# Two inner sums of a Strassen-Winograd product trade slots, and the software DMA queue is reordered

## The chip, the cores and the metric

One core of a Trainium2 chip runs the whole kernel; the other cores are idle. The metric is device time in microseconds, the median of three runs. A separate profiled execution gives the trace.

## The reference

x has 2048 rows of two layers of 1024 columns and is taken as a 2048 x 2048 matrix. The encoder multiplies it by a 2048 x 4096 matrix, adds a bias and applies relu. The decoder multiplies the result by a 4096 x 2048 matrix and adds a bias:

```
f     = relu(einsum('bld,ldf->bf', x, W_enc) + b_enc)
x_hat = einsum('bf,lfd->bld', f, W_dec) + b_dec
```

All of it is float32.

## The kernel before

**Tiles.** The work is four passes (encoder half 0 and 1, decoder half 0 and 1). A pass multiplies 2 x 2 blocks by the Strassen-Winograd scheme, with 7 products in place of 8. Each of these outer products is again split into 2 x 2 blocks, with 7 inner products. That makes 28 outer products (`u` is 0 to 27), each with 7 positions (`pos` is 0 to 6), 196 inner products in all. In a pass the seven outer products have the names O1, O2, O6, O5, O4, O3, O7, so outer 2, 9, 16 and 23 are the O6 of their passes. An inner product multiplies a 512 x 512 block A by a 512 x 512 block W. It is done in two halves (`c` is 0 or 1) of 24 matmuls each: each factor is split into a rounded part (`a_hi`, `w_hi`, made by ScalarE, L579 and L584) and the rest (`a_lo`, `w_lo`, made by VectorE, L646 and L654), and three of the four cross products are taken. These split halves live in a ring of 3.

**Slots.** An outer product has four blocks of A and four of W: 11, 12, 21, 22. Each is 1 MB (128 partitions x 2048 float32) and lives in one of six slots of `a_raw` or `w_raw`. Outer sums (S1 to S4, T1 to T4) are formed on the way in: SP loads the first term (`load`, L397), ScalarE negates it in place where the recipe says so (`negate`, L617), and POOL adds the second term with an accumulating DMA (`add_term`, L477). Where the sum is wanted again, POOL writes it back to HBM (`keep`, L484). Sides are 0 for A and 1 for W; below, A21 is block 21 of side A, W21 is block 21 of side W.

**Inner sums.** VectorE then forms the inner sums in place. On side A (`sum_a`): S3 = 11 - 21 goes over A21 (L663, position 0, needs the keep of A21 to have landed, since it overwrites it), S2 = 22 - S3 goes into the free slot G (L670, position 1), S1 = S2 + 11 (L675) and S4 = 12 - S2 (L677) at position 2. On side W (`sum_w`): L686 at position 0 (needs W12 and W22, and the keep of W12), L691 at position 1, L696 and L698 at position 3. `A_OF` and `W_OF` say which slot each position multiplies. Position 1 multiplies A12 by W21, both as loaded.

**Order.** Each engine runs an order written out by hand, in steps; a step is one inner product, and every engine is in order.

- SP at step `pos` 0 loads A11, W11, W12 of the next outer `v`, at 3 loads A21, A12, W22, at 4 loads A22, W21. It also copies first terms of later passes' sums in HBM (`copy_pre`, L411) and stores finished blocks (L406).
- ScalarE makes the splits, evacuates some PSUM tiles (L595), applies bias and relu (L606, L608), and negates by the table `NEG_AT`: each entry is a half step of the outer before, and an odd half step lies between the two halves of a step's splits.
- VectorE at each step does `a_lo`, `w_lo`, `a_lo`, then `sum_a`, then the second `w_lo`, then `sum_w`, then the evacuation of the step before (L723).
- POOL has one software DMA queue. At each step it first issues `add_pre` (L511: second terms of later passes' sums, HBM to HBM), then its list by `pos`, which the diff shows, then `store_onto` (L504). A POOL instruction that waits holds all that follow.

```
if step < PRODUCTS:
    u, pos = divmod(step, POSITIONS)
    make_lo_a(step, 0)
    make_lo_w(step, 0)
    make_lo_a(step, 1)
    sum_a(u, pos)
    make_lo_w(step, 1)
    sum_w(u, pos)
if step > 0 and not BY_ACT[step - 1]:
    evacuate(step - 1)
```

Of the kernel before, what the change touches and what calls it, by code (L numbers as in the profile page):

```python
# [34 lines left out]
POSITIONS = 7  # L35
FRESH_BANK = [True, True, False, True, False, False, False]

A_OF = ["11", "12", "G", "21", "11", "22", "12"]
W_OF = ["11", "21", "11", "12", "11", "21", "22"]

SUB_OF = ["11", "11", "21", "22", "22", "21", "12"]
# [69 lines left out]
def slots_of():  # L111

    a, w = [], []
    now = {"11": 0, "12": 1, "21": 2, "22": 3, "G": 4, "spare": 5}
    for u in range(OUTERS):
        a.append(now)
        now = {"11": now["spare"], "21": now["G"], "12": now["21"], "22": now["11"], "G": now["22"], "spare": now["12"]}
    now = {"11": 0, "21": 1, "12": 2, "22": 3, "spare0": 4, "spare1": 5}
    for u in range(OUTERS):
        w.append(now)  # L120
        now = {"11": now["spare0"], "12": now["spare1"], "22": now["12"], "21": now["11"], "spare0": now["22"], "spare1": now["21"]}
    return a, w
# [7 lines left out]
def counts():  # L130

    first, terms_before, terms, kept, kept_before = {}, {}, {}, {}, {}
    for side, slots in ((0, A_SLOTS), (1, W_SLOTS)):
        loads, adds, keeps = [0] * slots, [0] * slots, [0] * slots
        for u in range(OUTERS):
# [14 lines left out]


NEG_AT = {(0, "11"): (-1, 2), (1, "11"): (-1, 3), (1, "12"): (-1, 4), (0, "21"): (-1, 6),
          (0, "12"): (-1, 8), (1, "22"): (-1, 9), (0, "22"): (-1, 11), (1, "21"): (-1, 12)}
NEG_ORDER = sorted(((u + NEG_AT[side, b][0]) * 2 * POSITIONS + NEG_AT[side, b][1], list(NEG_AT).index((side, b)), u, side, b)
                   for u in range(OUTERS) for side, b in NEG_AT if recipe(u, side)[1][1])
NEG_COUNT = {(u, side, b): i + 1 for i, (_, _, u, side, b) in enumerate(NEG_ORDER)}
# [79 lines left out]
def build(nc, xT, w_enc, b_enc, w_dec, b_dec, out):  # L236
    f32, f32r = mybir.dt.float32, mybir.dt.float32r
    ALU, ACT = mybir.AluOpType, mybir.ActivationFunctionType
# [8 lines left out]
    with ExitStack() as ctx:  # L247
# [3 lines left out]
        def sem(name):  # L251
            return ctx.enter_context(nc.semaphore(name))
# [24 lines left out]
        a_summed = sem("a_summed")  # L277
# [22 lines left out]
        def chunks(u, pos):  # L300

            return 2 * (u * POSITIONS + pos + 1)
# [4 lines left out]
        def wait_loaded(eng, side, u, b):  # L307
            i = SLOT[side][u][b]
            eng.wait_ge(loaded[side][i], FIRST[side, u, b])
            if recipe(u, side)[1][2]:  # L310
                eng.wait_ge(term_added[side][i], TERMS[side, u, b])
# [9 lines left out]
        def wait_kept(eng, side, u, b):  # L321
            if is_kept(u, side):
                eng.wait_ge(kept[side][SLOT[side][u][b]], KEPT[side, u, b])
# [140 lines left out]
        @block.gpsimd  # L464
        def _(pool):
            def add_term(u, side, b):

                if u >= OUTERS or not recipe(u, side)[1][2]:
                    return
                _, (_, negate, (term,)) = recipe(u, side)  # L470
                s = SLOT[side][u][b]
                wait_source(pool, u, side, term, b)
                if negate:
                    pool.wait_ge(negated, NEG_COUNT[u, side, b])
                else:
                    pool.wait_ge(loaded[side][s], FIRST[side, u, b])
                pool.dma_start(raw[side][:, s, :], source(u, side, term, b), accum_op=ALU.add).then_inc(term_added[side][s], 16)  # L477

            def keep(u, side, b):
                if u >= OUTERS or not is_kept(u, side):  # L480
                    return
                name = OUTER[u % len(OUTER)][side]
                wait_loaded(pool, side, u, b)
                pool.dma_start(source(u, side, name, b), slot(side, u, b)).then_inc(kept[side][SLOT[side][u][b]], 16)  # L484

            def add_buffers(u, s):

                m = main_buffer(u)
                q = u * POSITIONS + LAST_PART[s]
                wait_evac(pool, q, PAIRS - 1)  # L490
                pool.dma_start(part(1 - m, s), part(m, s), accum_op=ALU.add).then_inc(added[1 - m][s], 16)

            def add_spilled(u, s):
                m = main_buffer(u)
                i, j = AT[s]
                pool.wait_ge(added[1 - m][s], ADDED[u, 1 - m, s])
                wait_stored(pool, m, s, STORED[of_outer(u, O4), m, s])
                pool.dma_start(part(m, s), spilled[u // len(OUTER), i, j, :, :], accum_op=ALU.add).then_inc(added[m][s], 16)

            def store_onto(u, how, b, c, s):  # L500

                wait_complete(pool, u, b, s)
                wait_stored(pool, UNDER[u, c, s][0], s, UNDER[u, c, s][1])
                pool.dma_start(result(u, c, s), part(b, s), accum_op=ALU.add).then_inc(final_stored[b][s], 16)  # L504

            def add_pre(p, side, b):
                to, terms = pre_terms(p, side, b)
                more = source(p * len(OUTER), side, terms[1], b)
                wait_source(pool, p * len(OUTER), side, terms[1], b)
                pool.wait_ge(pre_copied[side][b], 16 * (PRE_PASSES[side].index(p) + 1))  # L510
                pool.dma_start(to, more, accum_op=ALU.add, max_dma_last_dim=4 * COLS).then_inc(pre_added[side][b], 16)  # L511

            for step in range(STEPS):
                u, pos = divmod(step, POSITIONS)
                v = u + 1
                for p, side, b in PRE_AT.get(step - 2, []):
                    add_pre(p, side, b)
                q = step - 1
                w, sub = q // POSITIONS, SUB_OF[q % POSITIONS]
                if 0 <= q < PRODUCTS and LAST_PART[sub] == q % POSITIONS and what(w)[0][0] == "enc" and w % len(OUTER) == O7:  # L520
                    add_buffers(w, sub)
                if pos == 1:
                    add_term(v, 0, "11")
                    add_term(v, 1, "11")
                if pos == 2:
                    add_term(v, 1, "12")
                if pos == 3:
                    keep(v, 0, "11")
                    keep(v, 1, "11")
                    add_term(v, 0, "21")  # L530
                if pos == 4:
                    keep(v, 1, "12")
                    add_term(v, 0, "12")
                if pos == 5:
                    add_term(v, 1, "22")
                    keep(v, 0, "21")
                    add_term(v, 0, "22")
                if pos == 6:
                    add_term(v, 1, "21")
                    keep(v, 0, "12")  # L540
                    keep(v, 1, "22")
                if pos == 0 and u > 0:
                    keep(u, 0, "22")
                if pos == 1 and u > 0:
                    keep(u, 1, "21")
                q = step - 3
                w, sub = q // POSITIONS, SUB_OF[q % POSITIONS]
                if 0 <= q < PRODUCTS and LAST_PART[sub] == q % POSITIONS and what(w)[0][0] == "enc" and w % len(OUTER) == O7:
                    add_spilled(w, sub)
                for job in OUTPUT_AT.get(step, []):  # L550
                    if job[1] == ONTO:
                        store_onto(*job)

        @block.scalar
        def _(act):
            def wait_operand_a(u, pos):
                if pos in (0, 1, 5):
                    wait_loaded(act, 0, u, A_OF[pos])
                else:
# [79 lines left out]
        def _(dve):  # L639
# [16 lines left out]
            def sum_a(u, pos):  # L656
                a11, a12, a21, a22 = (slot(0, u, b) for b in A_BLOCKS)
                g = raw[0][:, A_SLOT[u]["G"], :]
                made = SUMS_EACH * u
                if pos == (0 if u > 0 else 1):  # L660
                    wait_loaded(dve, 0, u, "21")
                    wait_kept(dve, 0, u, "21")
                    dve.tensor_tensor(a21, a11, a21, ALU.subtract).then_inc(a_summed, 1)  # L663
                if pos == 1:
                    wait_loaded(dve, 0, u, "22")
                    if u > 0:
                        wait_kept(dve, 0, u - 1, "22")
                        dve.wait_ge(a_split, chunks(u - 1, 5))
                    dve.wait_ge(a_summed, made + S3)
                    dve.tensor_tensor(g, a22, a21, ALU.subtract).then_inc(a_summed, 1)  # L670
                if pos == 2:
                    wait_kept(dve, 0, u, "11")
                    dve.wait_ge(a_summed, made + S2)
                    dve.wait_ge(a_split, chunks(u, 1))
                    dve.tensor_tensor(a11, g, a11, ALU.add).then_inc(a_summed, 1)  # L675
                    wait_kept(dve, 0, u, "12")
                    dve.tensor_tensor(a12, a12, g, ALU.subtract).then_inc(a_summed, 1)  # L677

            def sum_w(u, pos):
                b11, b21, b12, b22 = (slot(1, u, b) for b in W_BLOCKS)  # L680
# [44 lines left out]
            for step in range(PRODUCTS + 1):  # L725
                if step < PRODUCTS:
                    u, pos = divmod(step, POSITIONS)
# [69 lines left out]
```

## Time and profile before

| what | value |
|---|---|
| median of 3 runs | 2208.82 us (2208.11 to 2210.19) |
| the profiled execution | 2215.02 us |
| its span in the trace | 2213.2 us |
| TensorE busy | 2148.8 us, 97% |
| VectorE busy | 1779.4 us, 80% |
| ScalarE busy | 1140.4 us, 52% |
| mean granted TensorE clock | 0.988 |
| q0, software queue (POOL) | 220.21 MB, 45.4% of 16 engines |
| q1, hardware queue (SP) | 326.13 MB, 37.5% of 16 engines |

Times in the rows are microseconds from the start of the span, so they belong to the profiled execution. A row of a timeline gives start, duration, engine and line, what is written from what, and in brackets the idle time of that engine just before it and what ended that idle time. A row of a table of stretches gives the stretch, its length, the busy time and number of instructions of PE (TensorE's matmuls), PEld (its weight loads), DVE (VectorE), ACT (ScalarE) and POOL, then the granted clock (1.00 is 2.4 GHz, 0.50 is 1.2 GHz), the share of DMA engines busy, and GB/s.

### The profile page before, as it was taken

The page shows a single profiled execution, that of the slowest core. Times are in us where ns is not written, and L with a number is a line of the kernel's source. Part 1 is how long each engine was busy: PE and PEld are TensorE (multiplying, and loading weights), DVE is VectorE, ACT ScalarE, POOL GpSimd, SP SyncE. Part 2 cuts the span into 40 slices and gives each one's busy share as a digit, 9 for nine tenths or more (in the row PEclk, how much of TensorE's full clock was granted, in tenths as well). Part 3 has the DMA queues.
Part 4 walks back from the last instruction along what each step waited for, and adds up shares of the span by engine and source line. Part 5 has one row for each costly group of instructions (what it writes and reads, how often), then busy time and mean ns, then how long its engine had stood idle before and what let it go on. Part 6 is the DMA issues. An engine that isn't in the chain of part 4 may idle for free.

```text
span 2213.2 us, 23172 instructions
## 1 busy us (share of the span) xinstructions
PE 2148.8 (97%) x9408; PEld 1775.9 (80%) x9408; DVE 1779.4 (80%) x1344; ACT 1140.4 (52%) x1123; POOL 171.2 (8%) x214
## 2 busy tenths in 40 slices
PE   7996999999999979999999999999999999999998
PEld 6885888888888868888888878888888877888886
DVE  7776889888778958988787788889777868888985
ACT  4563444565755535345575644556544444444542
POOL 0110000010100001000000101000000010000110
PEclk9998999999999989999999999999999999999999
DMA  9999656998998989688695998868876599688986
GB/s 338 306 308 280 193 155 194 296 296 280 282 322 256 313 267 252 196 252 270 190 293 171 320 336 239 269 199 252 258 216 183 144 313 284 160 220 223 241 207 147
DMA packets 73579, 548.90 MB, mean 248 GB/s; under 512 B 8769, under 2 KB 8769, under 8 KB 10305
## 3 DMA queue, kind: packets, MB, share of 16 engines
q0 software_dynamic: 30240, 220.21, 45.4%
q1 hardware_dynamic: 42656, 326.13, 37.5%
q8 instruction: 75, 1.23, 0.2%
q10 hardware_dynamic: 576, 1.07, 0.2%
q14 instruction: 32, 0.25, 0.0%
HBM read 408.97 MB, written 188.74 MB: 270 GB/s over the span
## 4 chain that ended last, share of the span: by engine, by line
PE 89%; DMA 6%; issue 2%; DVE 2%; ACT 0%; SPq 0%; DVEq 0%; POOLq 0%
PE ps L764 30%; PE ps L766 30%; PE ps L765 30%; DMA a_raw<-xT 1%; DMA a_raw<-x_sum 1%; DMA f_sum<-a_raw 1%; DMA x_sum<-a_raw 1%; DMA a_raw<-f_sum 1%; DMA a_raw<-f_raw 0%; DVE w_lo L654 0%; DVE a_raw L677 0%; DVE a_lo L646 0%; DVE w_raw L691 0%; DVE quarter L723 0%; ACT a_raw L617 0%
## 5 line engine op out<-in xcount | busy, mean ns | idle before, releaser
L764 PE MATMUL ps<-a_hi,w_hi 128*128 128x512 f32 x3136 | 1227.1, 391 | 54.3 <-issue 27.4
L765 PE MATMUL ps<-a_lo,w_hi 128*128 128x512 f32 x3136 | 1225.3, 391 | 0.0
L766 PE MATMUL ps<-a_hi,w_lo 128*128 128x512 f32 x3136 | 1225.0, 391 | 0.0
L579 ACT ACTIVATE a_hi<-a_raw 128x1024 fp32r<-128x1024 f32 x392 | 415.0, 1059 | 740.4 <-PE ps L766 721.1
L764 PEld LDWEIGHTS ps<-a_hi,w_hi 128*128 128x128 f32 x3136 | 592.3, 189 | 180.1 <-issue 57.2
L646 DVE TENSOR_TENSOR a_lo<-a_raw,a_hi 128x1024 fp32r<-128x1024 f32 x392 | 477.3, 1218 | 311.4 <-ACT a_hi L579 311.4
L766 PEld LDWEIGHTS ps<-a_hi,w_lo 128*128 128x128 f32 x3136 | 592.0, 189 | 123.7
L765 PEld LDWEIGHTS ps<-a_lo,w_hi 128*128 128x128 f32 x3136 | 592.5, 189 | 123.0
L654 DVE TENSOR_TENSOR w_lo<-w_raw,w_hi 128x1024 fp32r<-128x1024 f32 x392 | 477.0, 1217 | 34.4 <-ACT w_hi L584 34.4
L584 ACT ACTIVATE w_hi<-w_raw 128x1024 fp32r<-128x1024 f32 x392 | 410.4, 1047 | 181.7 <-DMA w_raw<-w_pre 52.7
L723 DVE TENSOR_TENSOR quarter<-ps,quarter 128x1024 f32<-128x1024 f32 x328 | 389.5, 1215 | 42.4 <-PE ps L766 42.4
L617 ACT ACTIVATE w_raw<-w_raw 128x2048 f32<-128x2048 f32 x64 | 121.9, 1904 | 21.3 <-DMA w_raw<-w_enc 8.9
L595 ACT ACTIVATE quarter<-ps 128x1024 f32<-128x1024 f32 x62 | 63.7, 1028 | 71.7 <-PE ps L766 71.6
L663 DVE TENSOR_TENSOR a_raw<-a_raw 128x2048 f32<-128x2048 f32 x28 | 64.0, 2284 | 26.9 <-DMA x_sum<-a_raw 19.7
L617 ACT ACTIVATE a_raw<-a_raw 128x2048 f32<-128x2048 f32 x36 | 68.5, 1904 | 28.8 <-DMA a_raw<-f_raw 20.0
L606 ACT ACTIVATE quarter<-quarter,b_enc_cols 128x512 f32<-128x512 f32 x128 | 81.5, 709 | 1.4 <-DMA quarter<-spilled 1.4
L686 DVE TENSOR_TENSOR w_raw<-w_raw 128x2048 f32<-128x2048 f32 x28 | 63.9, 2283 | 1.8 <-DMA w_raw<-w_enc 1.8
L698 DVE TENSOR_TENSOR w_raw<-w_raw 128x2048 f32<-128x2048 f32 x28 | 64.2, 2293 | 1.0
L670 DVE TENSOR_TENSOR a_raw<-a_raw 128x2048 f32<-128x2048 f32 x28 | 63.9, 2282 | 1.2 <-DMA a_raw<-xT 1.2
L691 DVE TENSOR_TENSOR w_raw<-w_raw 128x2048 f32<-128x2048 f32 x28 | 63.9, 2282 | 0.0
L677 DVE TENSOR_TENSOR a_raw<-a_raw 128x2048 f32<-128x2048 f32 x28 | 63.9, 2282 | 0.0
L675 DVE TENSOR_TENSOR a_raw<-a_raw 128x2048 f32<-128x2048 f32 x28 | 63.9, 2281 | 0.0
(26 smaller groups left out, 284.4 us busy)
## 6 DMA issues: line engine op xcount, KB each, us to landing
w_raw<-w_dec SPq DMA_DIRECT2D x48, 1024.0 KB, 13.1
w_raw<-w_enc SPq DMA_DIRECT2D x47, 1024.0 KB, 13.9
a_raw<-f_raw SPq DMA_DIRECT2D x40, 1024.0 KB, 8.5
f_raw<-quarter SPq DMA_DIRECT2D x32, 1024.0 KB, 14.1
a_raw<-xT SPq DMA_DIRECT2D x31, 1024.0 KB, 11.5
x_hat<-quarter POOLq DMA_DIRECT2D x30, 1024.0 KB, 14.9
a_raw<-x_sum SPq DMA_DIRECT2D x24, 1024.0 KB, 8.8
w_raw<-w_enc POOLq DMA_DIRECT2D x24, 1024.0 KB, 13.0
```

The source lines that it names most:

```text
L579: act.activation(a_hi[:, r, :], slot(0, u, A_OF[pos])[:, cols], ACT.Copy).then_inc(a_hi_made, 1)
L584: act.activation(w_hi[:, r, :], slot(1, u, W_OF[pos])[:, cols], ACT.Copy).then_inc(w_hi_made, 1)
L606: act.activation(tile, tile, ACT.Relu, bias=b_enc_cols[:, at:at + 1]).then_inc(finished, 1)
L617: act.activation(slot(side, u, b), slot(side, u, b), ACT.Copy, scale=-1.0).then_inc(negated, 1)
L646: dve.tensor_tensor(a_lo[:, r, :], slot(0, u, A_OF[pos])[:, cols], a_hi[:, r, :].bitcast(f32), ALU.subtract).then_inc(a_split, 1)
L654: dve.tensor_tensor(w_lo[:, r, :], slot(1, u, W_OF[pos])[:, cols], w_hi[:, r, :].bitcast(f32), ALU.subtract).then_inc(w_split, 1)
L663: dve.tensor_tensor(a21, a11, a21, ALU.subtract).then_inc(a_summed, 1)
L698: dve.tensor_tensor(b11, b22, b11, ALU.subtract).then_inc(w_summed, 1)
L723: dve.tensor_tensor(part(to, s)[:, cols], ps[q % 2 * PAIRS + n][:, :], part(before, s)[:, cols], ALU.add).then_inc(dve_evacs, 1)
L764: pe.matmul(bank, w_hi[:, r, w], a_hi[:, r, x], start=start, stop=False, skip_group_check=True)
L765: pe.matmul(bank, w_hi[:, r, w], a_lo[:, r, x], start=False, stop=False, skip_group_check=True)
L766: last = pe.matmul(bank, w_lo[:, r, w], a_hi[:, r, x], start=False, stop=stop, skip_group_check=True)
```

## The change

Three edits. Nothing is added or taken away in arithmetic.

1. S3 now goes into G and S2 over A21, with `A_OF`, the rotation of slots and the waits to match. S3 at position 0 no longer waits for the keep of A21; S2 at position 1 does. SP's order of loads stays as it is: A21 of the next outer now comes into the slot that held S2, A12 into the one that held S3.
2. POOL issues the addition into A12 ahead of the keep of W12 (position 4); the additions into A22 and W21 ahead of the keep of A21 (position 5; W21 was at position 6, behind that step's `add_pre`); and the keep of W21 at position 0 in place of position 1.
3. The negation of A22 moves from half step 11 to 10, that of W21 from 12 to 11.

```diff
-A_OF = ["11", "12", "G", "21", "11", "22", "12"]
+A_OF = ["11", "12", "21", "G", "11", "22", "12"]
...
-        now = {"11": now["spare"], "21": now["G"], "12": now["21"], "22": now["11"], "G": now["22"], "spare": now["12"]}
+        now = {"11": now["spare"], "21": now["21"], "12": now["G"], "22": now["11"], "G": now["22"], "spare": now["12"]}
...
-          (0, "12"): (-1, 8), (1, "22"): (-1, 9), (0, "22"): (-1, 11), (1, "21"): (-1, 12)}
+          (0, "12"): (-1, 8), (1, "22"): (-1, 9), (0, "22"): (-1, 10), (1, "21"): (-1, 11)}
...
                 if pos == 4:
+                    add_term(v, 0, "12")
                     keep(v, 1, "12")
-                    add_term(v, 0, "12")
                 if pos == 5:
                     add_term(v, 1, "22")
+                    add_term(v, 0, "22")
+                    add_term(v, 1, "21")
                     keep(v, 0, "21")
-                    add_term(v, 0, "22")
                 if pos == 6:
-                    add_term(v, 1, "21")
                     keep(v, 0, "12")
                     keep(v, 1, "22")
                 if pos == 0 and u > 0:
                     keep(u, 0, "22")
-                if pos == 1 and u > 0:
                     keep(u, 1, "21")
...
                 if pos == (0 if u > 0 else 1):
                     wait_loaded(dve, 0, u, "21")
-                    wait_kept(dve, 0, u, "21")
-                    dve.tensor_tensor(a21, a11, a21, ALU.subtract).then_inc(a_summed, 1)
-                if pos == 1:
-                    wait_loaded(dve, 0, u, "22")
                     if u > 0:
                         wait_kept(dve, 0, u - 1, "22")
                         dve.wait_ge(a_split, chunks(u - 1, 5))
+                    dve.tensor_tensor(g, a11, a21, ALU.subtract).then_inc(a_summed, 1)
+                if pos == 1:
+                    wait_loaded(dve, 0, u, "22")
+                    wait_kept(dve, 0, u, "21")
                     dve.wait_ge(a_summed, made + S3)
-                    dve.tensor_tensor(g, a22, a21, ALU.subtract).then_inc(a_summed, 1)
+                    dve.tensor_tensor(a21, a22, g, ALU.subtract).then_inc(a_summed, 1)
                 if pos == 2:
                     wait_kept(dve, 0, u, "11")
                     dve.wait_ge(a_summed, made + S2)
                     dve.wait_ge(a_split, chunks(u, 1))
-                    dve.tensor_tensor(a11, g, a11, ALU.add).then_inc(a_summed, 1)
+                    dve.tensor_tensor(a11, a21, a11, ALU.add).then_inc(a_summed, 1)
                     wait_kept(dve, 0, u, "12")
-                    dve.tensor_tensor(a12, a12, g, ALU.subtract).then_inc(a_summed, 1)
+                    dve.tensor_tensor(a12, a12, a21, ALU.subtract).then_inc(a_summed, 1)
```

## Rows read from the trace of the kernel before

**Rows 1.** Stretches: outer 4, 2, 10, 16, 23, and 5.4 us after a stall.
```profile
342.70:418.80 76.10, 76.10 (x337) 63.06 (x336) 65.73 (x51) 35.72 (x32) 5.69 (x8) 1.00 0.75 231
167.20:266.50 99.30, 80.81 (x337) 65.96 (x337) 68.85 (x52) 37.94 (x36) 5.69 (x8) 0.90 0.81 251
799.60:891.40 91.80, 79.00 (x338) 64.86 (x338) 65.94 (x51) 35.36 (x32) 6.09 (x7) 0.93 0.90 248
1272.20:1356.00 83.80, 78.63 (x338) 64.66 (x337) 67.79 (x52) 37.82 (x36) 7.19 (x9) 0.96 1.02 323
1812.90:1898.30 85.40, 79.30 (x338) 64.81 (x337) 68.81 (x52) 35.36 (x32) 6.33 (x8) 0.96 0.93 265
823.50:828.90 5.40, 5.40 (x13) 4.24 (x14) 5.40 (x4) 1.58 (x2) 0.00 (x0) 0.50 0.10 20
```

**Rows 2.** Timeline of TensorE: the first matmul of position 1 in outers 10 and 16.
```profile
823.49 0.77 PE L764 MATMUL ps<-a_hi,w_hi 128*128 128x512 f32 x1 [12.80 <-issue]
...
1288.39 0.76 PE L764 MATMUL ps<-a_hi,w_hi 128*128 128x512 f32 x1 [5.17 <-issue]
```

**Rows 3.** Timeline of VectorE in outer 4, and TensorE's matmul that uses L654's result.
```profile
350.89 2.28 DVE L670 TENSOR_TENSOR a_raw<-a_raw 128x2048 f32<-128x2048 f32 x1
...
366.51 1.21 DVE L654 TENSOR_TENSOR w_lo<-w_raw,w_hi 128x1024 fp32r<-128x1024 f32 x1
...
369.89 0.39 PE L764 MATMUL ps<-a_hi,w_hi 128*128 128x512 f32 x1
```

**Rows 4.** Timelines of ScalarE, POOL and VectorE, end of outer 9 and start of 10.
```profile
785.45 1.90 ACT L617 ACTIVATE w_raw<-w_raw 128x2048 f32<-128x2048 f32 x1
...
787.86 0.83 POOL L511 DMA_DIRECT2D w_pre<-w_dec  x1 [7.91 <-DMA w_pre<-w_dec]
788.39 1.21 POOL L477 DMA_DIRECT2D w_raw<-w_enc  x1
...
801.90 2.29 DVE L686 TENSOR_TENSOR w_raw<-w_raw 128x2048 f32<-128x2048 f32 x1 [1.84 <-DMA w_raw<-w_enc]
...
821.07 1.06 ACT L584 ACTIVATE w_hi<-w_raw 128x1024 fp32r<-128x1024 f32 x1 [20.16 <-DMA w_raw<-w_enc]
```

**Rows 5.** Timelines of POOL, VectorE and ScalarE, start of outer 16.
```profile
1266.77 0.56 POOL L484 DMA_DIRECT2D w_sum<-w_raw  x1 [2.45 <-DMA w_raw<-w_pre]
...
1271.15 2.29 DVE L663 TENSOR_TENSOR a_raw<-a_raw 128x2048 f32<-128x2048 f32 x1 [1.89 <-DMA f_sum<-a_raw]
...
1278.97 0.53 POOL L484 DMA_DIRECT2D f_sum<-a_raw  x1 [11.64 <-DMA a_raw<-f_sum]
...
1285.98 1.06 ACT L584 ACTIVATE w_hi<-w_raw 128x1024 fp32r<-128x1024 f32 x1 [12.53 <-DMA w_raw<-w_pre]
```

**Rows 6.** The same around the start of outer 23.
```profile
1815.30 2.29 DVE L663 TENSOR_TENSOR a_raw<-a_raw 128x2048 f32<-128x2048 f32 x1 [5.31 <-DMA f_sum<-a_raw]
...
1823.18 0.55 POOL L484 DMA_DIRECT2D f_sum<-a_raw  x1 [10.72 <-DMA a_raw<-f_sum]
...
1827.92 1.06 ACT L584 ACTIVATE w_hi<-w_raw 128x1024 fp32r<-128x1024 f32 x1 [13.75 <-DMA w_raw<-w_pre]
```

**Rows 7.** The DMA queues from 1825 to 1828 us (packets, MB, share of 16 engines).
```profile
q0 software_dynamic: 140, 1.02, 95.8%
```

**Rows 8.** The same three engines around the start of outer 2.
```profile
179.58 0.55 POOL L484 DMA_DIRECT2D w_sum<-w_raw  x1 [6.87 <-DMA w_raw<-w_pre]
...
184.05 2.29 DVE L663 TENSOR_TENSOR a_raw<-a_raw 128x2048 f32<-128x2048 f32 x1 [19.73 <-DMA x_sum<-a_raw]
...
195.98 1.06 ACT L584 ACTIVATE w_hi<-w_raw 128x1024 fp32r<-128x1024 f32 x1 [23.22 <-DMA w_raw<-w_pre]
```

**Rows 9.** VectorE, ScalarE, TensorE around the latest negation of W21 (for outer 27).
```profile
2112.87 1.22 DVE L654 TENSOR_TENSOR w_lo<-w_raw,w_hi 128x1024 fp32r<-128x1024 f32 x1
...
2113.45 1.92 ACT L617 ACTIVATE w_raw<-w_raw 128x2048 f32<-128x2048 f32 x1 [0.81 <-DMA w_raw<-w_dec]
...
2121.31 0.39 PE L764 MATMUL ps<-a_hi,w_hi 128*128 128x512 f32 x1
```

## The prediction

> **What bounds the kernel now.** TensorE does, nearly everywhere. I first cut the span into its 28 outer products. An outer without a stall takes 76.16 us with TensorE busy throughout (76.10 in the row, cut a little short) [rows 1]. 23 outers look like that; outer 0 carries the start-up, which the change leaves alone. Only outers 2, 10, 16 and 23 are longer: 99.3, 91.8, 83.8 and 85.4 us, so 23.1, 15.6, 7.6 and 9.2 above a clean one [rows 1]. These 55.5 us are all that the change can win. In each the last gap lies before the first matmul of position 1, which multiplies by W21. In outers 10 and 16 that matmul starts at 823.49 and 1288.39 [rows 2], 2.4 us after the row in which ScalarE had waited for the addition into W21 to land [rows 4, 5]. The same wait stands in outers 23 and 2 [rows 6, 8]. Outer 2 has a gap before this one as well: VectorE waited 19.73 us at L663 for the keep of A21 [rows 8].
>
> After a gap TensorE also runs at the lower clock: 13 matmuls in 5.4 us at a granted clock of 0.50, where 24 would fit at 1.00 [rows 1]. A long gap so costs about 2.7 us more.
>
> **How software transfers queue.** In outer 16 the landings follow each other: W22 at 1266.1 (each landing is some 0.1 ahead of a ScalarE or VectorE row that waited for it, 0.5 ahead of a POOL row), the keep of A21 at 1271.0, A22 at 1278.5, W21 at 1285.9 [rows 5]. So POOL's transfers land in the order of issue, an addition 7.4 us after the one before it, a keep 4.9. POOL runs well ahead of them, so only their order sets the landing. In outer 23 A22 follows the keep by 7.4 us, but W21 follows A22 by only 5.2 [rows 6], and in the last 3 us of that the software queue alone moves data [rows 7]. I read from this: an addition alone takes 5.0 us, a keep alone 2.6, and each 1 MB of SP's queue that takes turns with them adds 2.4 to 2.6.
>
> **The price of a late VectorE.** In a clean outer L670 starts 8.2 us after the outer (350.89 against 342.7), and VectorE runs without a gap until the last `w_lo` of position 2 ends at 367.72, 2.2 us before its matmul at 369.89 [rows 3]. So if L670 starts D later than that, TensorE loses D less 2.2. If W21 lands T after the outer's start, TensorE can start position 1 at T + 2.5 (clean: two halves of 5.44 in, at 10.9), and L670 comes at T + 3.45. The outer then loses the larger of T - 6.95 and T - 8.4 plus the clock's 2.7, if the clock falls. If the keep of A21, which L670 now needs, lands at K, the loss is at least K - 10.3. Check on outer 23 before: T is 1827.8 less 1812.9, 14.9, giving 8.0 and 9.2; measured 9.2.
>
> **The change, part by part.**
>
> *Outer 10, POOL's order.* No keep stands here. The addition into W21 was issued at 788.39, right behind `add_pre` at 787.86, which had waited 7.91 us for its copy; the negation of W21 had run from 785.45 to 787.35 [rows 4]. Now the addition belongs to position 5 and is first. W22's landed at 801.8 [rows 4]; W21's follows 7.4 us later, at 809.2 in place of 821.0, and `add_pre`, whose sum only a later pass reads, comes after. T is 9.6, the loss 2.7 in place of 15.6 (a gap of 1.2 should leave the clock up): **12.9 us won**. Bounds: from 801.8 to 821.0 are 19.2 us for two transfers, so one may have taken 11.8. If that is W21's own price wherever it stands, T is 14.0, the loss 8.3, and 7.3 is won; if VectorE costs nothing, the loss is 1.2 and 14.4 is won. I take 7.4, the spacing of rows 5.
>
> *Outer 16.* W21 no longer stands behind the keep of A21: 1285.9 less 4.9 is 1281.0, T 8.8, loss 1.9. The keep now comes last, at 1285.9, K 13.7, loss 3.4. That replaces 7.6: **4.2 won**. Bounds 1 (the clock falls too) and 5.8 (the keep costs nothing). The keep of W12 moves behind the addition into A12, but still ahead of W22's, so it lands by about 1259, 13 us before the outer whose first step needs it: nothing.
>
> *Outer 23.* SP's loads ran beside all of it until about 1825, and they will again, so only the keep's lone 2.6 us moves from before W21 to behind it: 1825.2, T 12.3. The keep ends at 1827.8, K 14.9, loss 4.6. By W21 the loss is 5.4, or 6.6 if the clock falls after a gap of 3.9. I take 6.0: **3.2 won**, bounds 0 and 4.6.
>
> *Outer 2.* S3 no longer waits 19.73 us [rows 8]. But position 1 still needs W21. From W22's landing at 179.0 to W21's at 195.9 [rows 8] are 16.9 us: a keep and two additions alone (12.6) and 4.3 of SP's. With the keep last and SP's share as it was, W21 lands 2.6 sooner, at 193.3, T 26.1: loss 19.2, with the clock 20.4. The keep at 195.9 gives 18.4. One long gap stands where two were: **2.7 won**, bounds 0 and 5.
>
> *The negations.* ScalarE does the same work earlier and may now wait for the loads of A22 and W21. It is 52% busy, and the splits behind the negation are ready early: `w_lo` of position 6 ends at 2114.1, its matmul is at 2121.3 [rows 9], 7.2 us of cover. Zero unless loads come much later (rival three). *The keep of W21* comes one step earlier; its reader, L696 at position 3, has then more room. *S3 into G* waits for the keep of the last outer's A22, issued a whole outer before. VectorE's instructions are as many and as long as before. SP's loads keep order and waits; the additions now precede the keeps beside them, within the same totals.
>
> The sum is 12.9 + 4.2 + 3.2 + 2.7 = 23.0 us. Against the profiled execution, 2215.0 (span 2213.2), that makes 2192.0. The median of the runs lies 6.2 us below that execution, presumably with shorter stalls; since before and after should shift alike, I subtract from the median: 2208.8 - 23.0 = **2186**.
>
> The Trainium skill ("DMA: Bandwidth & Descriptors", anatomy of one DMA) gives the moving part of a transfer as bytes over 436e9 per second, by our arithmetic 2.4 us for a keep of 1 MB, an estimate from that page. By it outer 16's W21 would come 2.4 us sooner, not 4.9, the outer would lose 4.4, and the sum would be 22.0. The trace shows 4.9 between those landings [rows 5], and I count with that.
>
> **The rivals.**
>
> *One: the wait for the keep of A21 only moves.* It now holds L670, and all of VectorE behind it. Were the keeps to land 4 to 5 us later than worked out, outers 2, 16 and 23 would win nothing and outer 10, which keeps nothing, still 12.9: 2196. For it: the keep goes behind two additions. Against: L670 comes 11 us after L663.
>
> *Two: W21 costs 11.8 in outer 10.* That outer then wins 7.3: 2191.6. For it: the 19.2 us for two transfers. Against: nowhere in outers 16 and 23 does an addition take over 7.5.
>
> *Three, the slower side: ScalarE stalls on the load of W21.* The negation now stands between the two halves of position 6, and the `hi` of the second half waits behind it, then `lo`, then TensorE. It decides when the load lands over 2.5 us later than outer 27's, the latest (2113.4, and 7.2 us of cover count from 2110.6, where `hi` would start undelayed, less 1.9 for the negation: 2115.9) [rows 9]. Six outers negate both A22 and W21 (2, 6, 16, 20, 23, 27). For over 0.2% slower each must lose (23 + 4.4)/6, 4.6 us, so loads must land some 7 us later. Then 2214. Against: nothing adds that much work ahead of SP's loads.
>
> *Four: no difference.* Order does not set landings, and W21 lands as late as before, with the last of its group: 2208.
>
> **How the numbers follow.** Forecast 0.62, rival one 0.14, rival two 0.13, three 0.04, four 0.05, more than all bounds 0.02. The bounds together give 8.3 to 29.8 us won, so 2179 to 2200.5; rivals one and two lie inside. I leave out the corner where every term is at its worst: **2178 to 2199**. A difference of 0.2%, 4.4 us, is about what can be told from none. Faster 0.90, within 0.06, slower 0.04.
>
> **What would show it.** Outer 10 at about 79 us, 16 at 79.6, 23 at 82.2, 2 at 96.6; L670, not L663, waiting for the keep in outers 2, 16 and 23; ScalarE's wait for W21 in outer 10 ending at about 809. I am wrong if outer 10 stays over 84 us, if clean outers leave 76.16, or if new gaps stand before position 6.

## The result and the profile after

The changed kernel takes 2184.1 us (median of 5 runs, 2182.8 to 2186.1) against 2208.8 before (5 runs, 2207.6 to 2211.5): a ratio of 0.9888, 95% interval 0.9877 to 0.9898. That is 24.7 us faster; 2186 was forecast.

First the stretches of the profile after, in the columns of [rows 1]: outer 4, then outers 2, 10, 16 and 23.

```profile
337.10:413.30 76.20, 76.20 (x338) 63.10 (x337) 65.83 (x51) 35.61 (x32) 5.68 (x8) 1.00 0.73 230
167.30:260.90 93.60, 78.88 (x337) 64.75 (x336) 66.05 (x51) 37.70 (x36) 5.09 (x7) 0.91 0.87 275
794.10:870.20 76.10, 76.10 (x337) 63.03 (x336) 65.63 (x51) 35.25 (x32) 6.03 (x7) 1.00 1.02 284
1251.00:1330.00 79.00, 76.97 (x337) 62.84 (x336) 65.78 (x51) 37.59 (x36) 7.13 (x9) 1.00 1.02 338
1787.00:1867.40 80.40, 77.22 (x337) 62.75 (x336) 65.74 (x51) 35.13 (x32) 6.39 (x8) 1.00 1.00 303
```

All other outers keep their 76.16 us. Outer 10 has become clean, with the clock at 1.00 throughout. Outers 16 and 23 also keep the full clock (0.96 before). Only outer 2 still sees the lower one.

Against [rows 1], outers 2, 10, 16 and 23 lose 17.4, 0, 2.8 and 4.3 us in place of 23.1, 15.6, 7.6 and 9.2. That is 24.5 in place of 55.5. The rest of the span is 2157.9 after and 2157.7 before, so these four stalls account for the whole difference of the two traces' spans, 30.8 us, within 0.2. Why the two profiled executions differ by more than the medians do is taken up with the first experiment.

Next the timelines of the profile after. In outer 10, ScalarE's wait for W21 and VectorE's start of S2 (now L669):

```profile
799.87 1.06 ACT L583 ACTIVATE w_hi<-w_raw 128x1024 fp32r<-128x1024 f32 x1 [4.54 <-DMA w_raw<-w_enc]
...
803.24 2.29 DVE L669 TENSOR_TENSOR a_raw<-a_raw 128x2048 f32<-128x2048 f32 x1
```

W21 landed 5.7 us after the outer's start at 794.1, where it took 21.4 before [rows 4]. S2 starts at +9.2 in place of the clean +8.2, one microsecond late, inside the 2.2 of slack.

In outer 16, the same two and the first matmuls of the two halves of position 2; then S2 in outer 23:

```profile
1258.95 1.06 ACT L583 ACTIVATE w_hi<-w_raw 128x1024 fp32r<-128x1024 f32 x1 [6.66 <-DMA w_raw<-w_pre]
...
1263.96 2.29 DVE L669 TENSOR_TENSOR a_raw<-a_raw 128x2048 f32<-128x2048 f32 x1 [1.56 <-DMA f_sum<-a_raw]
...
1274.23 0.47 PE L763 MATMUL ps<-a_hi,w_hi 128*128 128x512 f32 x1 [1.00 <-issue]
...
1280.95 0.47 PE L763 MATMUL ps<-a_hi,w_hi 128*128 128x512 f32 x1 [1.00 <-DVE w_lo L653]
...
1801.37 2.29 DVE L669 TENSOR_TENSOR a_raw<-a_raw 128x2048 f32<-128x2048 f32 x1 [1.51 <-DMA f_sum<-a_raw]
```

The wait for the keep of A21 has moved from L663 [rows 5, 6] to L669, as the edit says. In outer 16 W21 is in time (+7.8) and TensorE starts position 1 without a gap. The keep lands at +12.8 and S2 is 4.7 us late. Of that 2.8 reach TensorE: two idle spells of 1.00 us stand there, and the rest lies in its busy time, 76.97 us where a clean outer has 76.10 to 76.20.

In outer 2: VectorE's wait for W22, ScalarE's for W21, TensorE's gap, and S2:

```profile
175.94 2.29 DVE L685 TENSOR_TENSOR w_raw<-w_raw 128x2048 f32<-128x2048 f32 x1 [8.20 <-DMA w_raw<-w_pre]
...
190.67 1.06 ACT L583 ACTIVATE w_hi<-w_raw 128x1024 fp32r<-128x1024 f32 x1 [22.09 <-DMA w_raw<-w_pre]
...
193.09 0.77 PE L763 MATMUL ps<-a_hi,w_hi 128*128 128x512 f32 x1 [14.72 <-DVE w_lo L653]
...
194.77 2.29 DVE L669 TENSOR_TENSOR a_raw<-a_raw 128x2048 f32<-128x2048 f32 x1 [0.65 <-DMA x_sum<-a_raw]
```

One long gap stands where two were [rows 8]. The 19.73 us at L663 are gone, but W21 still lands 23.3 us into the outer. The keep is only 0.65 us behind.

### The profile page after: what moved, and what is told of

Same layout as the page of the kernel before. It is cut to its first block, busy times and chain, and to the rows that moved or that the text cites. A ratio compares the mean times of both kernels' runs of the same rounds, so it can differ in the third digit from the quotient of the medians.

```text
span 2182.4 us, 23183 instructions
## 1 busy us (share of the span) xinstructions
PE 2139.5 (98%) x9408; PEld 1768.1 (81%) x9408; DVE 1778.9 (82%) x1344; ACT 1139.2 (52%) x1123; POOL 171.3 (8%) x214
## 4 chain that ended last, share of the span: by engine, by line
PE 88%; DMA 6%; DVE 4%; issue 1%; ACT 0%; SPq 0%; DVEq 0%; POOL 0%; POOLq 0%; ACTq 0%
PE ps L763 29%; PE ps L764 29%; PE ps L765 29%; DMA w_raw<-w_pre 2%; DMA a_raw<-xT 1%; DMA f_sum<-a_raw 1%; DVE w_lo L653 1%; DMA w_raw<-w_dec 1%; DMA w_raw<-w_enc 1%; DVE a_lo L645 1%; DVE quarter L722 1%; DVE a_raw L676 1%; DVE w_raw L690 1%; DVE a_raw L674 0%; ACT w_raw L616 0%
## 5 line engine op out<-in xcount | busy, mean ns | idle before, releaser
L685 DVE TENSOR_TENSOR w_raw<-w_raw 128x2048 f32<-128x2048 f32 x28 | 64.0, 2285 | 8.2 <-DMA w_raw<-w_pre 8.2
L669 DVE TENSOR_TENSOR a_raw<-a_raw 128x2048 f32<-128x2048 f32 x28 | 64.0, 2287 | 6.1 <-DMA f_sum<-a_raw 3.1
L697 DVE TENSOR_TENSOR w_raw<-w_raw 128x2048 f32<-128x2048 f32 x28 | 64.2, 2292 | 1.0
L695 DVE TENSOR_TENSOR w_raw<-w_raw 128x2048 f32<-128x2048 f32 x28 | 64.1, 2289 | 0.0
L676 DVE TENSOR_TENSOR a_raw<-a_raw 128x2048 f32<-128x2048 f32 x28 | 64.0, 2288 | 0.0
L690 DVE TENSOR_TENSOR w_raw<-w_raw 128x2048 f32<-128x2048 f32 x28 | 64.0, 2286 | 0.0
L674 DVE TENSOR_TENSOR a_raw<-a_raw 128x2048 f32<-128x2048 f32 x28 | 64.0, 2287 | 0.0
## 6 DMA issues: line engine op xcount, KB each, us to landing
w_raw<-w_dec SPq DMA_DIRECT2D x48, 1024.0 KB, 13.7
f_raw<-quarter SPq DMA_DIRECT2D x32, 1024.0 KB, 13.1
a_raw<-xT SPq DMA_DIRECT2D x31, 1024.0 KB, 11.3
x_hat<-quarter POOLq DMA_DIRECT2D x30, 1024.0 KB, 14.4
```

Source lines behind the costliest of these rows:

```text
L676: dve.tensor_tensor(a12, a12, a21, ALU.subtract).then_inc(a_summed, 1)
L690: dve.tensor_tensor(b11, b12, b11, ALU.add).then_inc(w_summed, 1)
```

## The experiments

Below, "T" is again the landing of W21 and "K" that of the keep of A21, both counted from the start of the outer; a time with a sign, as +7.8, is counted from there too. "Loss" is an outer's time over 76.16 us.

### The kernel before once more

No edit.

> The kernel before, unchanged, profiled once more. The changed kernel's profiled execution agrees with its own runs (2184.2 against a median of 2184.1), the one of before lay 6.2 us above its runs. If that execution was merely a slow one, this profile should come near 2209 and the four stalls should sum to some 49 us, not 55.5; then the changed kernel won 24.7 us, of which outers 2, 10, 16 and 23 take less than the profiles' difference of 30.8 says. If recording itself costs the old order 6 us, this profile shows 2215 and 55.5 us again.

This execution took 2209.0 us, its span is 2207.2. Its stretches for outers 2, 10, 16 and 23:

```profile
167.30:264.60 97.30, 80.83 (x338) 65.84 (x337) 68.92 (x52) 37.69 (x36) 5.69 (x8) 0.91 0.83 256
797.70:886.00 88.30, 78.40 (x337) 64.47 (x336) 65.82 (x51) 35.37 (x32) 6.08 (x7) 0.94 0.93 259
1266.80:1349.90 83.10, 78.84 (x338) 64.73 (x338) 67.02 (x52) 37.81 (x36) 7.20 (x9) 0.96 1.02 326
1806.80:1892.20 85.40, 79.34 (x337) 64.84 (x337) 68.96 (x52) 35.36 (x32) 6.33 (x8) 0.96 0.92 266
```

The losses are 21.1, 12.2, 6.9 and 9.2, together 49.4. The execution that the prediction was worked out from was a long one of its kind, by 6.1 us, most of it in outers 10 and 2. This profiled execution lies among the unprofiled ones, so recording costs nothing that shows. Against this profile the change won 3.7, 12.2, 4.1 and 4.9 us, together 24.9; the medians differ by 24.7.

### Only the slots

```diff
 # as the changed kernel, but POOL's list and NEG_AT as before
```

> Only S3 and S2 trade slots; POOL's order and the negations stay as before. Theory (the landing of W21 sets the stall, and POOL's order sets that landing): W21 lands where it did, so outers 10, 16, 23 lose 15.6, 7.6 and 9.2 as before and outer 2 loses one long stall in place of two, about 23; time within 2 us of before. Rival (VectorE's wait for the keep of A21 at L663 was the stall): outers 2 and 23, perhaps 16, get 5 to 20 us shorter, 2190 to 2200.

2209.2 us, ratio 0.9998 (0.9989 to 1.0006): no difference. Outers 2, 10, 16 and 23 lose 22.1, 12.7, 6.9 and 7.8, together 49.5, against 49.4 in the profile just above. VectorE's waits at L663 are gone from the trace. In outer 2 the first matmul of position 1 has an idle spell of 18.98 us before it:

```profile
197.30 0.77 PE L764 MATMUL ps<-a_hi,w_hi 128*128 128x512 f32 x1 [18.98 <-DVE w_lo L654]
```

In the profile of before just above, two gaps stood there and the second ended at 197.53. Two waits became one, and W21 ends it at the same moment. The rival, that the 18 to 20 us at L663 were themselves worth something, falls.

### Only POOL's order

```diff
 # as the kernel before, but POOL's list as in the changed one
```

> Only POOL's order changes; S3 still overwrites A21 at position 0, and the negations stay. Theory: outer 10 keeps nothing, so it is clean (76.2, 15.6 won). In outers 2, 16 and 23 the keep of A21 now lands last of its group and S3 waits for it one position too early: L663 comes at +13 to +29 in place of -3, a loss of that lateness less about 2.2, so near 14 in outer 16, 15 in outer 23 and 28 in outer 2, in all about 57 against 55.5 before: no faster than before to within 5 us, 2205 to 2215. Rival (the order alone carries the gain): 2184 to 2190.

2227.6 us, ratio 1.0082 (1.0069 to 1.0096): slower by 17.5 us than the runs of before beside it, and slower than I expected. Outer 10 is clean, as expected. Outers 2, 16 and 23 lose 28.7, 13.8 and 17.2; expected were 28, 14 and 15. What I had not seen is outer 6, which loses 8.7. It keeps A21 too; its keep had landed 8.5 us ahead of the outer, and now lands behind the additions, past the time at which S3 wants it. VectorE's waits for keeps, summed over this trace, at the line of S3 (us in total, number of waits, the longest):

```profile
DVE a_raw L662 <- DMA x_sum<-a_raw: 42.0, 2, 30.6
DVE a_raw L662 <- DMA f_sum<-a_raw: 34.6, 2, 19.0
```

So POOL's whole order is worth nothing without the slots, except in outer 10, and the slots are worth nothing without the order.

### One addition, one position earlier

```diff
                 if pos == 5:
                     add_term(v, 1, "22")
                     keep(v, 0, "21")
                     add_term(v, 0, "22")
+                    add_term(v, 1, "21")
                 if pos == 6:
-                    add_term(v, 1, "21")
```

> One line of the kernel before: the addition into W21 goes from position 6 to the end of position 5, behind the keep of A21 and the addition into A22, but ahead of the next step's add_pre. Theory: only outer 10 has an add_pre there; it becomes clean (at most 1 us over 76.2) and 14 to 16 us are won, while outers 2, 16 and 23 stay as they were: 2193 to 2195. Rival two of the prediction (W21 costs 11.8 us in outer 10 wherever it stands): outer 10 still loses about 8, 2201.

2199.6 us, ratio 0.9954 (0.9941 to 0.9966): 10 us from moving one line past `add_pre`. Outers 2, 16 and 23 stay at 22.7, 7.0 and 9.0. Outer 10 falls to a loss of 2.1, so the time came out 5 us above my figure: part of that is that less was lost in outer 10 to begin with (12.2, not 15.6), and part that it did not become clean. POOL's timeline shows the new order, and ScalarE's wait for W21 ends at 807.98, T 8.8:

```profile
777.41 1.19 POOL L477 DMA_DIRECT2D w_raw<-w_enc  x1
787.27 0.87 POOL L477 DMA_DIRECT2D w_raw<-w_enc  x1 [8.67 <-ACT w_raw L617]
787.82 1.19 POOL L511 DMA_DIRECT2D w_pre<-w_dec  x1
...
807.98 1.06 ACT L584 ACTIVATE w_hi<-w_raw 128x1024 fp32r<-128x1024 f32 x1 [7.59 <-DMA w_raw<-w_enc]
```

W21 lands 7.5 us after W22 (800.4 and 807.9). The 11.8 of rival two belonged to its place behind `add_pre`, not to the addition: `add_pre`, which now comes behind W21, takes 9.6 us here (it lands at 817.5), and in the changed kernel the transfer that comes third, from 807.2 to 818.5, takes 11.3. The trace of before shows what is special about this stretch. From 807 to 820 us SP's queue moved 3.09 MB, 2.1 MB of it in packets of 64 KB, of which each held a DMA engine for about 2.5 us; a packet of an addition (8 KB) held one for 0.63. Whichever transfer stands in line then is late. That these packets are the reason is argued from the trace; no run took them away.

### Without the earlier negations

```diff
-          (0, "12"): (-1, 8), (1, "22"): (-1, 9), (0, "22"): (-1, 10), (1, "21"): (-1, 11)}
+          (0, "12"): (-1, 8), (1, "22"): (-1, 9), (0, "22"): (-1, 11), (1, "21"): (-1, 12)}
```

> The changed kernel with the negations of A22 and W21 back at half steps 11 and 12. Theory (the queue is full, so only order counts, and in outer 10 the negation ended before add_pre could start even in the kernel before): no difference from the changed kernel beyond 2 us, 2183 to 2187. Rival (the earlier negation is what gets the addition into W21 in early): outers 2, 10, 16 and 23 lose 2 to 3 us each, 2192 to 2196.

2187.0 us, ratio 0.9898 (0.9884 to 0.9911). The interval overlaps the changed kernel's (0.9877 to 0.9898). Losses are 19.1, 0, 2.3 and 4.7. So the negations are worth nothing that these runs can show. Up to 3 us is left open: the medians differ by 2.9, and W21 landed 2.1 us later in outer 2 and 2.0 later in outer 23. But W22's landing in outer 2 moved by as much between versions with the same order of POOL (+7.3 to +10.5).

### The keep of A21 between the additions

```diff
                     add_term(v, 0, "22")
-                    add_term(v, 1, "21")
                     keep(v, 0, "21")
+                    add_term(v, 1, "21")
```

> The changed kernel with the keep of A21 one place further ahead in POOL's order, between the additions into A22 and W21. Theory: W21 lands later by the keep's 2.6 to 4.9 us, so outers 16 and 23 lose 5.8 to 8.5 each in place of 2.8 and 4.3, outer 2 about 21 in place of 17.4: about 10 us slower than the changed kernel, 2192 to 2196. Rival one of the prediction (the wait for the keep of A21 at position 1 is what now costs most): the keep lands 7 us sooner, and outers 16 and 23 get shorter, 2178 to 2182.

2195.9 us, ratio 0.9942 (0.9930 to 0.9955), inside the theory's figure. Outers 2, 16 and 23 lose 21.8, 5.7 and 8.8. In outer 16 W21 now ends ScalarE's wait at 1267.74, and TensorE idles 3.83 us before position 1:

```profile
1267.74 1.06 ACT L583 ACTIVATE w_hi<-w_raw 128x1024 fp32r<-128x1024 f32 x1 [11.19 <-DMA w_raw<-w_pre]
...
1270.15 0.47 PE L763 MATMUL ps<-a_hi,w_hi 128*128 128x512 f32 x1 [3.83 <-issue]
```

T went from 7.8 to 12.4 in outer 16, from 23.3 to 27.9 in outer 2 and from 9.3 to 14.4 in outer 23: 4.6 to 5.1 us for one keep ahead of it. Rival one's reading, that the keep's own lateness is the larger cost, falls here: the keep came 5 to 8 us sooner and the kernel got 12 us slower.

### Two small exchanges undone, then one of them

```diff
                 if pos == 4:
-                    add_term(v, 0, "12")
                     keep(v, 1, "12")
+                    add_term(v, 0, "12")
...
                 if pos == 0 and u > 0:
                     keep(u, 0, "22")
+                if pos == 1 and u > 0:
                     keep(u, 1, "21")
```

> The changed kernel with the two smaller exchanges of POOL's order undone: the keep of W12 again ahead of the addition into A12, the keep of W21 again at position 1. Theory: in outer 10 the keep of outer 9's W21 again stands among the transfers of outer 10, W22 lands 3 us later and W21 at about 8.8 in place of 5.7, so this outer loses about 2 us (as with the one-line edit of before) and the others stay: 2185 to 2188. If these two exchanges do nothing, 2184; if the one at position 4 matters for the stalls, outers 16 and 23 change too.

2195.3 us, ratio 0.9936 (0.9924 to 0.9949): 11 us slower than the changed kernel where I expected 1 to 4. Outer 10 lost 1.6, as expected, but outers 16 and 23 lost 5.9 and 11.5. New gaps of 3.4 and 3.1 us stood before position 4. Next, only the second exchange was undone:

```diff
                 if pos == 0 and u > 0:
                     keep(u, 0, "22")
+                if pos == 1 and u > 0:
                     keep(u, 1, "21")
```

> The changed kernel with only the keep of W21 back at position 1, behind the additions into the next outer's A11 and W11. It splits the run that undid two exchanges. Theory (POOL stands still in the addition into W11 until ScalarE has negated it, and the keep of W21 behind it lands at +40, where L695 wants it at +35): the stall before position 4 in outers 16 and 23 comes back, 3.5 us each and the clock's share, and outer 10 loses 1 to 2; 2193 to 2196. If the exchange of the keep of W12 and the addition into A12 was the cause, 2184.

2199.0 us, ratio 0.9946 (0.9934 to 0.9959); on the same chip the changed kernel took 2183.9. So putting the keep of W21 back is enough for the whole loss. Outers 2, 10, 16 and 23 lose 19.6, 2.1, 8.3 and 9.8. In outer 16, POOL, VectorE and TensorE:

```profile
1275.89 0.88 POOL L477 DMA_DIRECT2D w_raw<-w_dec  x1 [20.30 <-ACT w_raw L617]
1276.46 0.86 POOL L484 DMA_DIRECT2D w_sum<-w_raw  x1
...
1295.13 2.29 DVE L696 TENSOR_TENSOR w_raw<-w_raw 128x2048 f32<-128x2048 f32 x1 [4.42 <-DMA w_sum<-w_raw]
...
1304.38 0.77 PE L764 MATMUL ps<-a_hi,w_hi 128*128 128x512 f32 x1 [3.72 <-DVE w_lo L654]
```

POOL stands still for 20.30 us in the addition into the next outer's W11, until ScalarE has negated that block. The keep of W21, in the queue behind it, is issued at 1276.46, 14.6 us after W21 itself had landed at 1261.9. It lands at +39.9 and holds L696. In the kernel before this chain was hidden by the stalls ahead of it: the keep landed at +40.2 there too, but everything else was 7 to 9 us late. The changed kernel issues this keep ahead of the block, and there it lands at +33.5:

```profile
1259.39 0.53 POOL L484 DMA_DIRECT2D w_sum<-w_raw  x1 [6.91 <-DMA w_raw<-w_pre]
```

With both exchanges undone the kernel was no slower than with this one alone (2195.3 and 2199.0, intervals overlapping), so the exchange at position 4 wins nothing that these runs show.

### Keeps moved further back

```diff
                 if pos == 3:
-                    keep(v, 0, "11")
-                    keep(v, 1, "11")
                     add_term(v, 0, "21")
...
                     add_term(v, 1, "21")
+                    keep(v, 1, "11")
                     keep(v, 0, "21")
+                    keep(v, 0, "11")
```

> The changed kernel with the keeps of A11 and W11 (issued at position 3, ahead of four additions) moved behind the addition into W21: then W11, A21, A11. Theory: W21 lands two keeps (5 to 10 us) sooner, while W11's keep is wanted at +11.5, A21's at +8.2 and A11's at +19.4. Outer 16 should be clean, outer 23 within 2 us of clean, outer 2 lose about 12 in place of 17.4: 10 to 14 us faster, 2170 to 2175. Rival (the keep of A21, now behind one more keep, holds L669 as long as before): at most outer 2 gains, 2180 to 2184.

2180.3 us, ratio 0.9864 (0.9849 to 0.9879): 4 us better than the changed kernel, not 10 to 14. W21 came at +13.2, +4.0 and +3.5 in outers 2, 16 and 23. The keep of A21 landed at +23.1, +14.0 and +13.0; in the changed kernel it was +27.3, +12.8 and +14.2. The losses are 13.1, 4.3 and 3.1, and outer 17 lost 1.4. The rival held: once W21 is in time, the keep sets the loss.

Next the same with another order of the three keeps; the edit is against the version just above:

```diff
+                    keep(v, 0, "21")
                     keep(v, 1, "11")
-                    keep(v, 0, "21")
                     keep(v, 0, "11")
```

> As the version with late keeps, but among the keeps behind the addition into W21 that of A21 comes first, then W11, then A11. Theory (in that version the keep of A21, landing at +13 to +14 in outers 16 and 23, set their loss of 3 to 4): it now lands one keep sooner, near +9, and outers 16 and 23 lose at most 1; in outer 2 the keep of W11, wanted by L690, comes last and the loss is about 9. In all about 10 of stalls: 2170 to 2174. Rival (W11's keep simply takes its place as the late one, behind L690): outers 16 and 23 lose 3 again, 2178 to 2181.

2178.6 us, ratio 0.9855 (0.9840 to 0.9870). The keep of A21 lands at +9.9 and +10.1 in outers 16 and 23, as expected, and outer 2 loses 7.8. But outers 16 and 23 lose 4.6 and 6.8, and the time is the one that the rival gave. In outer 16 VectorE now waits for three keeps in turn, those of A21, W11 and A12:

```profile
1251.49 2.29 DVE L669 TENSOR_TENSOR a_raw<-a_raw 128x2048 f32<-128x2048 f32 x1 [1.63 <-DMA f_sum<-a_raw]
...
1256.24 2.29 DVE L690 TENSOR_TENSOR w_raw<-w_raw 128x2048 f32<-128x2048 f32 x1 [1.33 <-DMA w_sum<-w_raw]
...
1267.86 2.29 DVE L676 TENSOR_TENSOR a_raw<-a_raw 128x2048 f32<-128x2048 f32 x1 [1.46 <-DMA f_sum<-a_raw]
```

The keep of A12 lands at +26.5, and S4 (L676), which starts at +21.6 in a clean outer, starts right then. In outer 23 the gaps stand before the second halves of positions 2, 5 and 6.

Last, only one keep is moved; the edit is against the changed kernel:

```diff
                 if pos == 3:
-                    keep(v, 0, "11")
                     keep(v, 1, "11")
...
                     keep(v, 0, "21")
+                    keep(v, 0, "11")
```

> The changed kernel with only the keep of A11 moved, from position 3 to behind the keep of A21. Theory: W21 and the keep of A21 both land one keep (2.6 to 4.9 us) sooner, so W21 at about +3 to +5 and the keep at +8 to +10 in outers 16 and 23, which become clean to within 1 us; outer 2 loses 12 to 13 in place of 17.4. About 13 of stalls against 24.5: 2171 to 2175. Rival (the order of additions is already good enough and outer 17 or 24 fills up instead): 2180 to 2184.

2175.6 us (4 runs, 2173.0 to 2180.3), ratio 0.9847 (0.9834 to 0.9861). This is the lowest median, though the interval overlaps that of the version above. Beside the changed kernel on the same chip (below), it is some 8 us faster. Its profiled execution, with a span of 2178.5, was the slowest of the four. In it outer 2 loses 10.8, outer 16 2.1, outer 17 0.7 and outer 23 7.2. The largest gap left in outer 23 stands before the second half of position 6:

```profile
1850.99 1.92 ACT L616 ACTIVATE w_raw<-w_raw 128x2048 f32<-128x2048 f32 x1 [8.45 <-DMA w_raw<-w_dec]
...
1856.39 0.47 PE L763 MATMUL ps<-a_hi,w_hi 128*128 128x512 f32 x1 [2.99 <-DVE w_lo L653]
```

This is the mechanism of rival three, in outer 24's W21: SP's load of it lands 12.6 us ahead of the outer, ScalarE waits 8.45 us for it in the negation, and the `hi` behind it comes too late. The version above has the same gap (2.59 us). Why the load is so late no run isolates.

### The changed kernel once more

No edit.

> The changed kernel once more, beside the three above on one chip, as their reference: 2182 to 2186 by every theory, with the losses of outers 2, 16 and 23 within 2 us of 17.4, 2.8 and 4.3 and outer 10 clean.

2183.9 us, ratio 0.9883 (0.9869 to 0.9896). The losses are 17.1, 0, 2.9 and 4.5.

## Why the prediction was right, and where not

**What bounds it: right.** The four stalls are the whole difference. Span less stalls is 2157.7, 2157.8 and 2157.9 us in the profile used, the second one of before and the one after.

**W21's landing, set by POOL's order: right, and shown.** The slots alone won nothing. One addition ahead of `add_pre` won 10 us. One keep put back ahead of W21 cost 12.

**The price of a late VectorE: right to 0.4 us.** In outer 16 after, K is 12.8: K less 10.3 gives 2.5, measured 2.8. In outer 23, K is 14.2: 3.9, measured 4.3. In outer 2, T less 8.4 is 14.9, and with the clock's 2.7 it is 17.6; measured 17.4.

**The terms.** Forecast and measured, in us:

| outer | loss forecast | loss after | won, forecast | won, against the profile used | won, against the second profile |
|---|---|---|---|---|---|
| 10 | 2.7 | 0 | 12.9 | 15.6 | 12.2 |
| 16 | 3.4 | 2.8 | 4.2 | 4.8 | 4.1 |
| 23 | 6.0 | 4.3 | 3.2 | 4.9 | 4.9 |
| 2 | 20.4 | 17.4 | 2.7 | 5.7 | 3.7 |
| sum | 32.5 | 24.5 | 23.0 | 31.0 | 24.9 |

Each loss was put too high, since the transfers came sooner than worked out: T was 5.7, 7.8, 9.3 and 23.3 where 9.6, 8.8, 12.3 and 26.1 were forecast, and K, which sets the losses of outers 16 and 23, was 12.8 and 14.2 where 13.7 and 14.9 were. The step that failed in outer 10 is the landing of W22 that it starts from, "W22's landed at 801.8". The 7.4 held (792.4 and 799.8), but W22 itself came at -1.7 in place of +2.2. With the keep of W21 back at position 1 it comes at +1.3 and T is 8.8. So the exchange that I priced at nothing, moving outer 9's keep of W21 out of outer 10's queue, is worth 3 us there. In outer 23, likewise, W22 came 3 us sooner (-5.6 in place of -2.6), while the 2.6 between the two orders held. No run isolates why; with both small exchanges undone it came at -3.3, with that of the keep of W21 alone at -5.2, so the exchange at position 4 may be a part of it. In outer 2 W22 came 2 to 3 us sooner and varies by as much between versions. By the prediction's own figures the lower bound in outer 16 should have been 1.5, not 1 (7.6 less 3.4 and 2.7).

**The keep of W21: the step that missed.** It "comes one step earlier; its reader, L696 at position 3, has then more room", and was costed at zero. It costs nothing, but I did not ask what would be late next. Once the stalls at position 1 shrink, a keep landing at +40 is late for L695 at +35. Without this exchange the change would have won 10 us, not 25 (2199.0 against 2183.9 and 2209.4). That is what the one line past `add_pre` wins by itself (2199.6). So the slots and the rest of the order brought nothing on top of that line until this keep was moved as well. What the one line and this keep would give together, with the slots left as they were, no run shows. The late keep (+40.2 in outer 16) was in the trace before.

**The base: wrong, and it made up for the terms.** That "before and after should shift alike" between profiled execution and median did not hold. The profiled execution of before had 6.1 us more in its stalls than the second one, that of after (2184.25) lay on its median. Against the profile used, I missed by 8 us. That the median was met to 2 is luck: losses after that were put 8.0 us too high were subtracted from losses before that were 6.1 too high.

**The negations, SP's loads, S3 into G: nothing, as forecast**, to within what the runs tell.

**The clock.** It stayed up in outers 16 and 23 (granted 1.00), where no idle spell before a matmul is longer than 1.0 us; the forecast had given outer 23 half of a fall, since it expected one gap of 3.9.

**The rivals.** One: the wait for the keep did move, and sets what is left in outers 16 and 23, but the keeps landed 0.7 to 1.4 us sooner than worked out, not 4 to 5 us later. Two fell with the one-line edit. Three is absent from the changed kernel; its mechanism shows in the two versions with the lowest medians. Four fell: W21's landing follows POOL's order.

**The price of one keep.** Moved ahead of W21, a keep cost 4.6 us in outers 2 and 16 and 5.1 in outer 23, so the landing rows (4.9) were the right source for outer 16. By the Trainium skill ("DMA: Bandwidth & Descriptors", anatomy of one DMA) a keep of 1 MB moves in 2.4 us, an estimate from that page. This trace agrees where the software queue moves alone: in outer 23 of the changed kernel, from 1801.5 to 1806 us, two keeps land 2.7 and 2.4 us after the one before. Beside SP's queue it is not the cost.

## What to carry to other kernels

In a full DMA queue whose transfers land in order, a transfer's price is paid by whatever stands behind it: put what the next matmul needs ahead of what only a later reader needs, and write down for each transfer when it lands and when it is wanted. Such an order can need a buffer that is not overwritten so early; here the exchange of slots was worth nothing by itself, and the whole order without it cost 17.5 us, though one line of it won 10. Before counting a won stall, list what would be late next: here a write-back behind a 20 us block of its issuing engine, and in the version with the lowest median a load ahead of a negation.

## What was not expected of the hardware

Two profiled executions of one program differed by 6 us in outers 2, 10 and 16 alone, with the rest of the span equal to 0.1 us. The difference goes with the landings of queued transfers: the addition into W21 landed at +21.4 and +18.4 in outer 10, at +28.7 and +27.8 in outer 2, at +13.7 and +12.8 in outer 16. Here a trace's clean stretches could be trusted to 0.1 us, the stall of one outer only to some 3.
